# Output product of the attention layer in three F32R terms instead of one F32 product

## What was changed

ScalarE's copy of the attention product becomes a rounding to F32R (`attn_hi`), VectorE subtracts it from the PSUM tile and writes the rest (`attn_lo`), and the tile is free after that. The weights are split in the same way in slot 3 of the first step, by ScalarE and GpSimd. The product of each pair is the sum of hi x hi, hi x lo and lo x hi. The rounded identity goes away, and all idle matmuls use the F32 one, half as many in `pro1` as before.

```diff
@@ -79,7 +79,7 @@
 
 
...
-SLOTS = {'pe': ['scores', 'a', 'project', 'turn', 'b', 'attend', 'c'], 'act': ['exp0', 'qk', 'exp1', 'a', 'turned', 'b', 'c', 'attended', 'norm'], 'dve': ['max0', 'max1', 'a', 'qk', 'b', 'sums', 'turned', 'c'], 'pool': ['b', 'a', 'norm', 'c'], 'pe0': ['attend6', 'turn', 'project', 'start', 'attend7'], 'act0': ['turned', 'attend6', 'qk', 'start', 'attend7'], 'dve0': ['turned', 'start', 'qk']}
+SLOTS = {'pe': ['scores', 'a', 'project', 'turn', 'b', 'attend', 'c'], 'act': ['exp0', 'qk', 'exp1', 'a', 'turned', 'b', 'c', 'attended', 'norm'], 'dve': ['max0', 'max1', 'a', 'qk', 'b', 'sums', 'turned', 'c', 'attended'], 'pool': ['b', 'a', 'norm', 'c'], 'pe0': ['attend6', 'turn', 'project', 'start', 'attend7'], 'act0': ['turned', 'attend6', 'qk', 'start', 'attend7'], 'dve0': ['turned', 'attend6', 'start', 'qk', 'attend7']}
 SECTIONS = {
     "pro0": BEFORE["pro0"], "pro1": BEFORE["pro1"], "first": ORDER, "loop": ORDER, "pre": ORDER, "last": ORDER,
     "tail": LATE,
@@ -134,8 +134,9 @@
         wqk_sb = sb("wqk_sb", [P, 2, 2, 2 * HD])
         wv_sb = sb("wv_sb", [P, 2, 2, HD])
         wo1_sb = sb("wo1_sb", [P, NP, P])
+        wo1_hi = sb("wo1_hi", [P, NP, P], F32R)
+        wo1_lo = sb("wo1_lo", [P, NP, P], F32R)
         ident = sb("ident", [P, P])
-        ident_r = sb("ident_r", [P, P], F32R)
         head_ones = sb("head_ones", [P, 3 * HT])
         minus_half = sb("minus_half", [P, H0])
         one = sb("one", [P, 1])
@@ -207,7 +208,8 @@
 
         prob_sum = sb("prob_sum", [P, 2, 2, ET])
         rden = sb("rden", [P, 2, 2, ET])
-        attnT = sb("attnT", [P, NP, E])
+        attn_hi = sb("attn_hi", [P, NP, E], F32R)
+        attn_lo = sb("attn_lo", [P, NP, E], F32R)
         y_sb = sb("y_sb", [P, E])
         yn = y_sb[:, :].rearrange("p (t n) -> p t n", t=ET)
         st3 = sb("st3", [P, ET, 6])
@@ -226,7 +228,7 @@
 
         x_in, u_loaded, out_stored = sem("x_in"), sem("u_loaded"), sem("out_stored")
         in_cst, in_state, in_mix, in_l0a, in_l0b, in_l1a, in_wv0, in_wv1, in_wo1 = (sem(f"in_{n}") for n in ("cst", "state", "mix", "l0a", "l0b", "l1a", "wv0", "wv1", "wo1"))
-        setup, round_s = sem("setup"), sem("round_s")
+        setup = sem("setup")
         scr_ready = sem("scr_ready")
         scr_free = [sem(f"scr_free{n}") for n in range(2)]
         stats1, mean1, eps1, rstd1_s, xhat_s = (sem(n) for n in ("stats1", "mean1", "eps1", "rstd1_s", "xhat_s"))
@@ -255,7 +257,8 @@
         probT_s = [sem(f"probT_s{h}") for h in range(2)]
         pv_s = sem("pv_s")
         rden_s = sem("rden_s")
-        attn_s = sem("attn_s")
+        attn_hi_s, attn_s = sem("attn_hi_s"), sem("attn_s")
+        wo1_hi_s, wo1_lo_s = sem("wo1_hi_s"), sem("wo1_lo_s")
         y_s = sem("y_s")
         stats3, mean3, eps3, rstd3_s, yn_s = (sem(n) for n in ("stats3", "mean3", "eps3", "rstd3_s", "yn_s"))
 
@@ -479,6 +482,12 @@
                                 stage(section, b, name)
                         if w == "norm":
                             normalise(b, p)
+                    if section == "first" and p == 3:
+                        pool.wait_ge(wo1_hi_s, 1)
+                        for n in range(2):
+                            h = slice(n * (NP // 2), (n + 1) * (NP // 2))
+                            pool.tensor_tensor(wo1_lo[:, h, :], wo1_sb[:, h, :], wo1_hi[:, h, :],
+                                               ALU.subtract).then_inc(wo1_lo_s, 1)
                     if p == 4:
                         keep_z(section, b)
                     if p == 6 and section != "last":
@@ -607,7 +616,7 @@
                 if p == 0 and section != "first":
 
                     act.wait_ge(scr_ready, use(section, "Y'", b)[1])
-                act.activation(attnT[:, p, :], o_ps[:, :], ACT.Copy).then_inc(attn_s, 1)
+                act.activation(attn_hi[:, p, :], o_ps[:, :], ACT.Copy).then_inc(attn_hi_s, 1)
 
             def values(section, b, name):
                 bank, ready, _ = use(section, name, b)
@@ -659,12 +668,13 @@
                             turned(b, p - 1)
                         if w == "attended" and p > 1:
                             attended(section, b, p - 2)
+                    if section == "first" and p == 3:
+                        act.wait_ge(in_wo1, 16)
+                        act.activation(wo1_hi[:, :, :], wo1_sb[:, :, :], ACT.Copy).then_inc(wo1_hi_s, 1)
 
 
             act.wait_ge(setup, 1)
             act.activation(warm[:, :], carrier[:, 0:1], ACT.Exp)
-            act.wait_ge(setup, START_STEPS)
-            act.activation(ident_r[:, :], ident[:, :], ACT.Copy).then_inc(round_s, 1)
             act.wait_ge(in_cst, 16)
             for name in BEFORE["pro0"]:
                 stage("pro0", -2, name)
@@ -859,6 +869,10 @@
             def sums(b, p):
                 dve.wait_ge(prob_s, 16 * b + (2 * p + 2))
                 dve.reciprocal(rden[:, p % 2, :, :], prob_sum[:, p % 2, :, :]).then_inc(rden_s, 1)
+
+            def attended(section, b, p):
+                dve.wait_ge(attn_hi_s, NP * b + (p + 1))
+                dve.tensor_tensor(attn_lo[:, p, :], o_ps[:, :], attn_hi[:, p, :], ALU.subtract).then_inc(attn_s, 1)
 
             def add_z(section, b):
 
@@ -954,6 +968,8 @@
                             stage(section, b, name)
                     if w == "turned" and section != "first":
                         turned(b - 1, NP - 1)
+                    if w in ("attend6", "attend7") and section != "first":
+                        attended(section, b - 1, int(w[6]))
                     if w == "qk":
                         qk_out(b, 0)
                 for p in range(NP):
@@ -971,12 +987,16 @@
                             sums(b, p)
                         if w == "turned" and p > 0:
                             turned(b, p - 1)
+                        if w == "attended" and p > 1:
+                            attended(section, b, p - 2)
                 if section == "loop":
 
                     dve.wait_ge(out_stored, 16 * b)
 
             def tail():
+                attended("tail", B - 1, NP - 2)
                 turned(B - 1, NP - 1)
+                attended("tail", B - 1, NP - 1)
                 add_z("tail", B)
                 finish("tail", B)
                 finish_normed("tail", B)
@@ -1191,9 +1211,12 @@
             def output(section, b, pairs=range(NP)):
 
                 ps = scratch(section, b, "Y'") if 0 in pairs else scr[use(section, "Y'", b)[0]]
+                pe.wait_ge(wo1_lo_s, 2)
                 for p in pairs:
                     pe.wait_ge(attn_s, NP * b + (p + 1 - NP))
-                    last = pe.matmul(ps[:, 0:E], wo1_sb[:, p, :], attnT[:, p, :], start=(p == 0), stop=(p == NP - 1))
+                    for i, (w, a) in enumerate(((wo1_hi, attn_hi), (wo1_hi, attn_lo), (wo1_lo, attn_hi))):
+                        last = pe.matmul(ps[:, 0:E], w[:, p, :], a[:, p, :], start=(p == 0 and i == 0),
+                                         stop=(p == NP - 1 and i == 2))
                 if NP - 1 in pairs:
                     last.then_inc(scr_ready, 1)
 
@@ -1268,9 +1291,8 @@
             pe.wait_ge(setup, START_STEPS)
             def fill(section, name):
 
-                idle, times = (ident, 1) if section == "pro0" else (ident_r, 2)
-                for _ in range(times * FILL.get((section, name), 0)):
-                    pe.matmul(o_ps[:, 0:P], idle[:, :], idle[:, :], start=True, stop=True)
+                for _ in range(FILL.get((section, name), 0)):
+                    pe.matmul(o_ps[:, 0:P], ident[:, :], ident[:, :], start=True, stop=True)
 
             for name in BEFORE["pro0"]:
                 fill("pro0", name)
@@ -1280,14 +1302,12 @@
                     pe.wait_ge(in_l0a, 16 * 3)
                     pe.wait_ge(setup, SETUP_STEPS)
                 stage("pro0", -2, name)
-            pe.wait_ge(round_s, 1)
             for name in BEFORE["pro1"]:
                 fill("pro1", name)
                 if name == "wo":
                     pe.wait_ge(in_l0b, 16)
                 stage("pro1", -1, name)
             pe.wait_ge(in_l1a, 32)
-            pe.wait_ge(in_wo1, 16)
             run_steps(pe, step, tail)
     return nc
```

## What the kernel has to compute

```python
# L1, for each b: h = Wq[i] @ z[:, s:e] + Wi[i] @ u[:, s:e]; q, k, v = split(h, 3)
score = jnp.einsum('bndi,bndj->bnij', rq, k) * SCALE
prob = jax.nn.softmax(score, axis=-1)
attn_vec = jnp.einsum('bnij,bndj->bndi', prob, v)
attn_vec = attn_vec.reshape(bsz, N_HEAD * D_HEAD, qlen)
attn_out = jnp.einsum('od,bdl->bol', Wo, attn_vec) + bo[None, :, None]
x = attn_out + z1ss
return (x - m) * jax.lax.rsqrt(var + LN_EPS)
```

## Baseline

| what | value |
|---|---|
| median of 3 runs | 566.46 us (565.33 to 566.63) |
| profiled execution, its own time | 566.09 us |
| span in the profile | 564.4 us |
| granted TensorE clock, share of full speed | 0.996 |
| TensorE busy (matmul) | 549.4 us, 97% |
| VectorE busy | 371.4 us, 66% |
| ScalarE busy | 356.9 us, 63% |
| GpSimd busy | 210.8 us, 37% |
| chain that ended last | PE 93%, DVE 4%, POOL 2%, ACT 1%, issue 1% |

### Profiler output for the unedited kernel

One profiled execution on the slowest core, in us unless ns is written; L12 is line 12 of the kernel. 1 busy time (PEld: TensorE's weight loads), 2 busy tenths in 40 slices (PEclk: granted clock), 3 DMA queues, 4 the chain that ended last, 5 costly groups with the idle time before them and its releaser, 6 DMA issues.

```text
span 564.4 us, 12572 instructions
## 1 busy us (share of the span) xinstructions
PE 549.4 (97%) x4408; PEld 441.2 (78%) x4408; DVE 371.4 (66%) x896; ACT 356.9 (63%) x1090; POOL 210.8 (37%) x239
## 2 busy tenths in 40 slices
PE   7999989999999999999999999999999999999995
PEld 7988868787887778777887779778887777777673
DVE  3556775876778675876678666886678567544652
ACT  1304167874787557874787558773777567856781
POOL 3463462344415263344415263353514252211311
PEclk9999999999999999999999999999999999999998
DMA  6840000000000000000000000000000000000000
GB/s 214 334 170 10 2 2 1 2 20 2 1 2 2 28 0 0 0 28 0 0 0 0 28 0 0 0 22 6 0 0 0 20 0 2 2 10 1 1 11 9
DMA packets 6077, 13.11 MB, mean 23 GB/s; under 512 B 992, under 2 KB 4640, under 8 KB 5280
## 3 DMA queue, kind: packets, MB, share of 16 engines
q1 hardware_dynamic: 6048, 12.72, 6.3%
HBM read 11.67 MB, written 1.05 MB: 23 GB/s over the span
## 4 chain that ended last, share of the span: by engine, by line
PE 93%; DVE 4%; POOL 2%; ACT 1%; issue 1%; POOLq 0%; DVEq 0%; ACTq 0%
PE o_ps L1187 11%; PE qk_ps L1136 11%; PE s_ps L1162 10%; PE t_ps L1175 10%; PE qk_ps L1137 10%; PE scr L1151 9%; PE scr L1011 5%; PE scr L1018 5%; PE o_ps L1273 5%; PE scr L1196 4%; PE scr L1086 3%; PE scr L1048 2%; PE scr L1037 1%; PE scr L1024 1%; PE scr L1093 1%; POOL hrstd L444 1%
## 5 line engine op out<-in xcount | busy, mean ns | idle before, releaser
L588 ACT ACTIVATE prob<-s_ps,nmax 128x256 f32<-128x256 f32 x256 | 118.9, 474 | 31.9 <-DVE nmax L853 31.9
L853 DVE TENSOR_REDUCE nmax<-s_ps 128x2 f32<-128x512 f32 x128 | 82.4, 685 | 55.9 <-PE s_ps L1162 55.8
L457 POOL TENSOR_TENSOR prob<-prob,rden 128x512 f32<-128x512 f32 x64 | 66.5, 1040 | 119.5 <-DVE rden L861 119.5
L1136 PE MATMUL qk_ps<-z_sb,wqk_sb 128*128 128x128 f32 x512 | 102.2, 281 | 0.0
L1137 PE MATMUL qk_ps<-u_sb,wqk_sb 128*128 128x128 f32 x512 | 99.1, 275 | 0.0
L1136 PEld LDWEIGHTS qk_ps<-z_sb,wqk_sb 128*128 128x128 f32 x512 | 78.1, 191 | 4.2
L1137 PEld LDWEIGHTS qk_ps<-u_sb,wqk_sb 128*128 128x128 f32 x512 | 77.7, 192 | 0.0
L421 POOL TENSOR_TENSOR chain<-states,kr_sb 128x512 f32<-128x512 f32 x32 | 40.4, 1266 | 97.7 <-DVE states L768 97.7
L1187 PE MATMUL o_ps<-probT,v_sb 128*64 128x256 f32 x512 | 69.4, 392 | 1.0 <-DVE probT L857 1.0
L1175 PE MATMUL t_ps<-ident,prob 128*128 128x128 f32 x512 | 66.9, 274 | 0.4 <-POOL prob L457 0.3
L444 POOL TENSOR_TENSOR hrstd<-hve,minus_half 128x32 f32<-128x32 f32 x8 | 43.5, 5435 | 55.2 <-DVE hve L796 55.2
(11 more groups left out here) (136 smaller groups left out, 1034.0 us busy)
## 6 DMA issues: line engine op xcount, KB each, us to landing
l0w_sb<-in_l0w SPq DMA_DIRECT2D x2, 1024.0 KB, 6.6
wqk_sb<-in_wqkv SPq DMA_DIRECT2D x1, 2048.0 KB, 9.2
wqk_sb<-in_winj SPq DMA_DIRECT2D x1, 2048.0 KB, 13.6
x_sb<-in_x SPq DMA_DIRECT2D x8, 128.0 KB, 2.1
u_in<-in_ctx_in SPq DMA_DIRECT2D x8, 128.0 KB, 2.1
wv_sb<-in_wqkv SPq DMA_DIRECT2D x1, 1024.0 KB, 16.1
wv_sb<-in_winj SPq DMA_DIRECT2D x1, 1024.0 KB, 17.9
out_z<-o_sb SPq DMA_DIRECT2D x8, 128.0 KB, 1.7
```

The source lines that it names most:

```text
L457: pool.tensor_tensor(x, x, r, ALU.mult).then_inc(norm_s[h], 1)
L588: last = act.activation(prob[:, par, h, it, :], s_ps[h][:, it, :], ACT.Exp, bias=nmax[:, par, h, it:it + 1], accum_out=prob_sum[:, par, h, ...
L853: dve.tensor_reduce(nmax[:, p % 2, h, :], s_ps[h][:, :, :], AX.X, ALU.max, negate=True).then_inc(max_s, 1)
L1136: pe.matmul(dst, wqk_sb[:, 0, lt, o], z_sb[:, lt * P:(lt + 1) * P], start=True, stop=False)
```

## Timing with the edit

Change in run time: +1.9%.

| what | before | changed kernel |
|---|---|---|
| median time | 566.02 us (565.33 to 566.63, 4 runs) | 576.43 us (575.49 to 577.72, 4 runs) |
| ratio | | 1.0186, 95% interval 1.0157 to 1.0215 |
| profiled execution, its own time | 566.09 us | 577.72 us |
| span in the profile | 564.4 us | 576.0 us |

The account below looks back on a forecast made before the run. The prediction took TensorE, 97% busy, to set the time. Its terms summed as 566.5 - 5.2 (product) + 0.35 + 1.3 (ends of steps) + 0.35 (tail) + 0.5 (weights), about 563.8 us, range 560.5 to 567.5.

Parts of the forecast that it names:

- The step that failed: At seven ends of a step, the subtraction delays pair 6's attention product by half of 0.35 us: 1.3 us in all.
- The term for the product: Output product on TensorE: three F32R instructions replace two F32 per pair, removing 5.2 us over 64 pairs.
- The tail: Kernel end: 0.35 us before pair 6's attention product; last pair's subtraction adds 0.45 us, less 0.1 for its shorter product.
- The split of the weights: First step: ScalarE and GpSimd operations of about 1 us each may hold TensorE for 0.5 us once.
- The way to a slower kernel that the prediction named: VectorE waits in each of 64 slots for ScalarE's late copy: 0.1 us each, 570 us; chance of slower 0.16.

## Review

### Why the prediction was wrong

The forecast was 563.8 us, range 560.5 to 567.5, faster; the kernel took 576.43 us.

**The main cause.** The subtraction that frees the PSUM tile of the attention product stands at the end of slot 7 in VectorE's order, behind the stage `ffn`, which waits for a TensorE product of the same name. TensorE issues that ffn product and then at once the attention product that needs the tile. So at the end of each step TensorE waits for VectorE, which waited for TensorE: 1.4 to 1.8 us, seven times, 11.9 us. With that one subtraction moved ahead of the stage, and all work the same, the kernel took 564.55 us, 11.9 us less than the changed kernel (11.5 us, each against its own runs of the kernel before). That this equals the sum of the seven waits is chance: in the profiled execution a stretch at half clock came on top of them, and the moved subtraction still costs 0.3 us in most steps. With the subtraction alone added to the kernel before, its product left in F32, it took 580.86 us, 15.2 us more than the 565.65 us of the kernel before beside it.

**The step that failed** was the price of this place. The prediction saw that the product of pair 6 needs the tile of pair 5, but took the delay from the end of the kernel, where the subtraction adds 0.35 us, less than its own 0.42 us (0.33 us was measured in the tail), and allowed half of that at the seven other ends of a step, 1.3 us in all (seven halves of 0.35 us are 1.2). Measured are 11.9 us. The last step has no ffn stage, so its rows could not show what stands between ScalarE's copy and VectorE's next free moment in the other steps. In the trace of before, the rows at 314.81 to 316.88 us show it: VectorE waits for the ffn product and runs two operations from 316.07 to 317.12 us, and TensorE's attention product had already begun at 315.87 us. A subtraction put behind those two could not end before 317.12 + 0.42, about 317.5 us. That alone gives at least 317.5 - 315.87 = 1.6 us for that step, an estimate that could be read off before anything was run; 1.83 us was measured there.

The Trainium skill (TensorE: Matmul & The Clock Gate, Architectural detail) says that ScalarE and VectorE are strict FIFO, that is, they run their instructions in the order in which they are queued. The trace of the changed kernel agrees: the subtraction's inputs were there at 321.47 us, VectorE was idle until 322.24 us, and the subtraction ran at 323.20 us, after the two operations ahead of it.

**The term for the product had the right sign and was too large.** The forecast was that three F32R instructions in place of two of F32 save 5.2 us over 64 pairs. One F32R instruction passes every 0.12 us, at the upper edge of what was taken (0.112 to 0.12), and a step gains 0.51 us, not 0.65 us: 3.5 us in seven steps and 0.36 us in the tail. With the subtraction left out the whole kernel took 562.37 us, 3.3 us less than before. Part is given back once: in the step before the last, the transposes at 471.80 us wait for GpSimd's normalisation, 0.6 us. It stands behind a GpSimd operation of 5.44 us that starts at 465.29 us, before the output product ends at 466.30 us, so a shorter product does not bring it forward. With the subtraction in its better place the change gained 1.1 us against the kernel before, where 2.7 us were forecast.

**Unforeseen: the clock.** In the profiled execution TensorE ran at half its clock (granted clock 0.50) after one of the waits, 1.5 us more for the same attention product and transposes (1.94 us before, 3.44 us after).

**The tail** was forecast well: 0.35 us for the subtraction of pair 6 and 0.35 us for the last subtraction with the shorter last product; measured 0.33 and 0.38 us. The 0.36 us that the product of the first six pairs saves between them belong to the term for the product. **The split of the weights** was given 0.5 us, with about 1 us on ScalarE and 2 us on GpSimd. It took 1.05 us there and 1.28 + 2.20 us here, and cost nothing that shows: the kernel without the subtraction but with the split was level with the kernel before at its first step and 0.64 us ahead right after its first output product, which gains 0.5 us by itself.

**The way to a slower kernel that the prediction named** (VectorE waits in every slot for ScalarE's late copy and so delays the maxima, the exponentials and the next scores, 570 us) is not what happened: ScalarE's exponentials waited 34.5 us in all for the maxima against 31.9 us before, and between the ends of the steps TensorE kept its distance to the kernel before, but for the output product, the stretch at half clock and the 0.6 us above. The direction came out as in this rival, the place did not.

### What to carry to other kernels

When a second engine joins the chain that frees a buffer, its price isn't the length of its operation: look at what stands ahead of it in that engine's fixed order and whether that waits for the very engine which needs the buffer next. Read this at each kind of step, not at the last one, which often lacks a stage. Put an operation whose inputs are ready ahead of one that still waits: here that order alone was worth 11.5 to 11.9 us of 576.43, while the shorter product was worth 3.3 us.

### What the runs showed of the hardware

A short idle time of TensorE can cost twice. The stretches of the changed kernel around its third long wait (length in us; busy us of PE, PEld, DVE, ACT and POOL; then PEclk, the granted clock as a share of full speed, 1.00 for 2.4 GHz and 0.50 for 1.2 GHz; then DMA share and GB/s):

```profile
253.00:255.00 2.00, 2.00 (x15) 1.16 (x12) 1.36 (x4) 1.23 (x5) 1.93 (x2) 1.00 0.12 41
255.00:257.00 2.00, 0.31 (x2) 0.00 (x0) 1.18 (x3) 0.47 (x2) 0.35 (x1) 1.00 0.53 144
257.00:259.00 2.00, 1.94 (x9) 1.03 (x10) 0.00 (x0) 0.00 (x0) 0.00 (x0) 0.58 0.03 11
259.00:260.50 1.50, 1.50 (x8) 1.50 (x8) 0.00 (x0) 0.61 (x2) 0.00 (x0) 0.50 0.00 0
260.50:262.50 2.00, 2.00 (x17) 1.88 (x16) 1.60 (x5) 0.26 (x1) 0.04 (x1) 0.94 0.00 0
```

TensorE was busy for 0.31 us of the 2 us from 255 to 257, and then the clock fell to 0.50; with TensorE busy throughout it rose again after 260.5 us. The next wait was as long (1.75 us both times) and the clock stayed at 1.00:

```profile
322.00:324.00 2.00, 0.25 (x3) 0.17 (x4) 1.18 (x3) 0.27 (x1) 0.15 (x1) 1.00 0.48 131
324.00:326.00 2.00, 2.00 (x18) 1.53 (x17) 0.00 (x0) 0.44 (x1) 0.00 (x0) 1.00 0.00 0
```

The six other waits of this execution were followed by no fall. So a wait of this kind now and then costs 1.5 us more. The profiled executions of the kernel before, of the one with the moved subtraction and of the one without it show no such stretch between the prologue and the tail. The four runs of the changed kernel fall in two pairs: 575.49 and 575.54 us at a mean granted clock of 0.996, 577.33 and 577.72 us at 0.993. The profiled one is that of 577.72 us; that the pair at 575.5 us had no such stretch is inferred from its clock, not seen in a timeline. The kernel before with the subtraction alone added shows the same after its fourth wait, here in three stretches:

```profile
323.00:324.50 1.50, 1.15 (x8) 0.68 (x8) 0.11 (x1) 0.00 (x0) 0.00 (x0) 0.77 0.07 25
324.50:326.50 2.00, 2.00 (x10) 1.65 (x9) 0.00 (x0) 0.50 (x2) 0.00 (x0) 0.50 0.00 0
326.50:328.50 2.00, 2.00 (x17) 2.00 (x16) 1.60 (x5) 0.37 (x2) 0.00 (x0) 0.82 0.00 0
```

The Trainium skill (TensorE: Matmul & The Clock Gate, Part 1) says that the slow clock is the default state and that activity releases it. The traces agree in that both falls came right after such a wait, and that the clock rose again under dense work.
